# First stage: scores computed from the diagonal on and the rest transposed, x^T loaded, x split by three engines

**Trace summary.** The page is one execution under the profiler, slowest core; times in us unless marked ns, Lnnn a source line. Parts: engine busy times, 40 slices in busy tenths (PEclk is TensorE's granted clock), DMA queues, the critical chain, the costliest instruction groups (busy, mean ns, idle before and its releaser), DMA issues.

```text
span 1652.0 us, 22026 instructions
## 1 busy us (share of the span) xinstructions
PE 1498.8 (91%) x7332; PEld 1214.2 (73%) x7332; DVE 1048.3 (63%) x2091; ACT 789.7 (48%) x1506; POOL 733.4 (44%) x914
## 2 busy tenths in 40 slices
PE   4999996995899999999999998579899999999996
PEld 3777775874687877778787876467688888888885
DVE  4698846874888888888888778545424334234233
ACT  1333334644877878687878777321212222222121
POOL 3486742663444545454545445213243333333331
PEclk9999997997999999999999999889999999999998
DMA  4121102224000202020202020222110110100100
GB/s 152 52 102 51 50 1 71 76 89 141 1 1 1 77 1 77 2 77 1 77 1 77 1 96 1 83 96 90 33 51 1 51 51 0 51 32 18 51 26 26
DMA packets 41797, 80.00 MB, mean 48 GB/s; under 512 B 2416, under 2 KB 3440, under 8 KB 41712
## 3 DMA queue, kind: packets, MB, share of 16 engines
q1 hardware_dynamic: 41712, 78.93, 13.7%
HBM read 53.75 MB, written 25.17 MB: 48 GB/s over the span
## 4 chain that ended last, share of the span: by engine, by line
PE 57%; DVE 10%; POOL 4%; issue 3%; ACT 3%; DMA 1%; SPq 0%; POOLq 0%; DVEq 0%; ACTq 0%
PE f_inner L57 22%; PE g_side L1381 12%; PE f_down L1792 9%; PE g_score L57 5%; PE g_turned L1401 5%; DVE g_ptl L1305 2%; PE g_output L1427 2%; PE g_output L1429 2%; DVE g_neg_max L1291 2%; DVE f_wl L1716 1%; POOL g_prob L1016 1%; PE f_inner L1764 1%; POOL g_power L990 1%; DVE g_q L1220 1%; ACT g_pth L1167 1%
## 5 line engine op out<-in xcount | busy, mean ns | idle before, releaser
L1016 POOL TENSOR_SCALAR g_prob<-g_prob,g_inv_sum 128x512 f32<-128x512 f32 x256 | 178.7, 698 | 308.4 <-DVE g_inv_sum L1296 308.4
L57 PE MATMUL f_inner<-f_xth,f_wh 128*128 128x512 f32 x704 | 281.3, 400 | 15.8 <-DVE f_wl L1716 12.7
L57 PE MATMUL f_inner<-f_xtl,f_wh 128*128 128x512 f32 x704 | 279.5, 397 | 0.0
L1685 DVE SCALAR_TENSOR_TENSOR f_hidden<-f_inner,f_inner_scale,f_silu 128x512 f32<-128x512 f32 x88 | 66.0, 750 | 313.8 <-PE f_inner L57 313.8
L1574 POOL TENSOR_TENSOR f_hl<-f_hidden,f_hh 128x512 fp32r<-128x512 f32 x88 | 128.1, 1456 | 296.8 <-DVE f_hh L1691 296.8
L1626 ACT ACTIVATE f_silu<-f_inner,f_inner_scale 128x512 f32<-128x512 f32 x88 | 60.7, 690 | 413.8 <-PE f_inner L57 413.8
L1291 DVE TENSOR_REDUCE g_neg_max<-g_score 128x1 f32<-128x512 f32 x256 | 175.4, 685 | 83.9 <-PE g_score L57 82.7
L1125 ACT ACTIVATE g_prob<-g_score,g_neg_max 128x512 f32<-128x512 f32 x256 | 177.0, 691 | 96.9 <-DVE g_neg_max L1291 94.7
L1305 DVE TENSOR_TENSOR g_ptl<-g_turned,g_pth 128x512 fp32r<-128x512 f32 x256 | 173.8, 679 | 15.6 <-ACT g_pth L1167 13.6
L1401 PE MATMUL g_turned<-identity,g_prob 128*128 128x128 f32 x1024 | 155.2, 274 | 27.1 <-DVE g_ptl L1305 27.0
L57 PEld LDWEIGHTS f_inner<-f_xth,f_wh 128*128 128x128 f32 x704 | 133.1, 189 | 54.6 <-DVE f_wl L1716 17.5
(11 more groups left out here) (200 smaller groups left out, 3460.3 us busy)
## 6 DMA issues: line engine op xcount, KB each, us to landing
x_resident<-x SPq DMA_DIRECT2D x8, 1024.0 KB, 7.0
x_mixed<-x_resident SPq DMA_DIRECT2D x8, 1024.0 KB, 4.4
x_pair<-x_mixed SPq DMA_DIRECT2D x8, 1024.0 KB, 7.8
g_res<-x_mixed SPq DMA_DIRECT2D x8, 1024.0 KB, 6.1
x_attended<-g_res SPq DMA_DIRECT2D x8, 1024.0 KB, 5.1
x_pair<-x_attended SPq DMA_DIRECT2D x8, 1024.0 KB, 5.7
factor<-factors SPq DMA_DIRECT2D x7, 1024.0 KB, 5.2
out<-x_pair SPq DMA_DIRECT2D x7, 1024.0 KB, 4.3
```

What stands on the lines that cost most here:

```text
L57: last = nc.tensor.matmul(out, lhsT, rhs, start=(n == 0), stop=(n == len(pairs) - 1))
L1016: nc.gpsimd.tensor_scalar(prob[:, at, :], prob[:, at, :], inv_sum[:, at:at + 1], 1.0, ALU.mult, ALU.mult).then_inc(prob_ready, 1)
```

**Timings so far.**

| what | value |
|---|---|
| median of 3 runs | 1653.04 us (1651.66 to 1653.26) |
| the profiled execution: its own time / its span | 1653.88 us / 1652.0 us |
| busy over the span: PE, DVE, ACT, POOL | 1498.8, 1048.3, 789.7, 733.4 us |
| mean granted TensorE clock | 0.969 of full speed |
| DMA over the span | 80.00 MB, mean 48 GB/s |

**Task.**

```python
# first block: column attention on the normalised x
xn = layernorm(x)
scores = einsum('bci,bcj->bij', xn, xn)          # 512 x 512 a batch, symmetric
weights = softmax(scores, axis=-1)
context = einsum('bij,bcj->bci', weights, xn)
x = x + layernorm(context)
# then
x = x + layernorm(layernorm(x) @ sum(factors) / sqrt(8) + bias)
x = x + layernorm(grouped_attention(layernorm(x)))
x = x + layernorm(gated_ffn(layernorm(x)))
```

**Modification.**

- Score tile t is multiplied only from column 128 t on. ScalarE copies the part right of the diagonal block of tiles 0 to 2 to SBUF, and TensorE transposes those blocks into the left part of the later tiles.
- x^T comes as a new input, laid out outside the kernel, and is loaded per batch. It is not normalised: a row's scale and shift drop out in the normalising of the context, where `eps` is multiplied by the row's variance plus `eps` (`raw_eps`). TensorE no longer transposes x.
- GpSimd computes `x * rs`, ScalarE the high part `x * rs + shift` rounded to fp32r, VectorE `(x * rs + shift) - high` in one operation. The normalised x is no longer stored.
- The factors are summed by an accumulating DMA that GpSimd issues, in place of a VectorE addition.
- The output's statistics and scales are made per half (two tiles), four `normed` buffers stand for two, all batches are written out in place of loops, and the order of the work on every engine is new.

```diff
-        xn = sb("xn", [P, 2, T, N])
+        scaled = sb("scaled", [P, T, N])
+        xt = sb("xt", [P, T, N])
...
-        normed = sb("normed", [P, 2, N])
-        factor = sb("factor", [P, T, N])
+        upper = [sb(f"upper{t}", [P, N - (t + 1) * P]) for t in range(T - 1)]
+        normed = sb("normed", [P, 4, N])
...
+            def load_half(b, h):
+                if b > 0:
+                    sp.wait_ge(xtl_ready, (b - 1) * T + 2 * h + 2)
+                sp.dma_start(xt[:, 2 * h:2 * h + 2, :],
+                             rows_of(xt_in, b)[:, 2 * h:2 * h + 2, :]).then_inc(xt_loaded[h], 16)
...
             def scales_of(b):
-                wait_alone(pool, s, stats, b + 1)
+                pool.wait_ge(stats, b + 1)
+                nc.gpsimd.tensor_scalar(raw_eps[:, b % T, :], mv[:, :, 1], EPS, EPS, ALU.add, ALU.mult)
                 row_scales(nc, s, pool, mv, ve[:, :], rs[:, :], shift[:, :], s.minus_half[:, :],
                            pool_step, b * 2).then_inc(scales, 1)
...
-            def lo_of(b, p, t):
-                pool.wait_ge(xh_ready, b * T + t + 1)
-                nc.gpsimd.tensor_tensor(xl[:, p, t, :], xn[:, p, t, :], xh[:, p, t, :].bitcast(F32),
-                                        ALU.subtract).then_inc(xl_ready, 1)
-
-            def normalise(b, p, t):
-                wait_alone(pool, s, inv_ready, b * T + t + 1)
+            def scaled_x(b, tiles):
+                if tiles[0] == 0:
+                    pool.wait_ge(scales, b + 1)
+                for t in tiles:
+                    if b > 0:
+                        pool.wait_ge(xl_ready, (b - 1) * T + t + 1)
+                    nc.gpsimd.tensor_scalar(scaled[:, t, :], s.x[:, b * T + t, :], rs[:, t:t + 1], 1.0,
+                                            ALU.mult, ALU.mult).then_inc(scaled_ready, 1)
+
+            def probabilities(b, p, t):
...
+            def output_scales(b, h):
+                half = slice(2 * h, 2 * h + 2)
+                pool.wait_ge(ostats, b * 2 + h + 1)
+                nc.gpsimd.tensor_tensor(ove[:, half], omv[:, half, 1], raw_eps[:, b % T, half], ALU.add)
+                nc.gpsimd.tensor_scalar(oshift[:, half], omv[:, half, 0], -1.0, None, ALU.mult).then_inc(opool, 1)
+                pool.wait_ge(opool, b * 4 + h * 2 + 1)
+                nc.gpsimd.tensor_tensor(ors[:, half], ove[:, half], s.minus_half[:, half], ALU.pow).then_inc(opool, 1)
+                pool.wait_ge(opool, b * 4 + h * 2 + 2)
+                nc.gpsimd.tensor_tensor(oshift[:, half], oshift[:, half], ors[:, half], ALU.mult).then_inc(oscales, 1)
...
+            def add_factor(b):
+                if b == 1:
+                    pool.wait_ge(factor_loaded, 16)
+                else:
+                    pool.wait_ge(factor_summed, (b - 1) * 16)
+                nc.gpsimd.dma_start(s.factor_sum[:, :, :], rows_of(factors, b),
+                                    accum_op=ALU.add).then_inc(factor_summed, 16)
...
+            def body(b, p, first, last):
+                if not first:
+                    add_factor(b)
+                if b >= 2:
+                    output_scales(b - 2, 1)
+                    add(b - 2, 0)
+                    add(b - 2, 1)
+                    add(b - 2, 2)
+                probabilities(b, p, 0)
+                if last:
+                    following.row_scales(nc, s, pool)
+                else:
+                    scales_of(b + 1)
+                probabilities(b, p, 1)
                 if not last:
-                    for t in range(T):
-                        lo_of(b + 1, 1 - p, t)
-
-            over_batches_two_behind(pool, body)
-            output_scales(B - 2)
-            for t in range(T):
+                    scaled_x(b + 1, (0, 1, 2))
+                probabilities(b, p, 2)
+                if not last:
+                    scaled_x(b + 1, (3,))
+                if not first:
+                    output_scales(b - 1, 0)
+                probabilities(b, p, 3)
+                if b >= 2:
+                    add(b - 2, 3)
...
+            def hi_of_xn(b, p, t):
+                if t == 0:
+                    act.wait_ge(scales, b + 1)
+                    if b >= 2:
+                        act.wait_ge(scored, (b - 1) * T)
+                nc.scalar.activation(xh[:, p, t, :], s.x[:, b * T + t, :], ACT.Identity, bias=shift[:, t:t + 1],
+                                     scale=rs[:, t:t + 1]).then_inc(xh_ready, 1)
+
+            def copy_upper(b, t):
+                act.wait_ge(scored, b * T + t + 1)
+                nc.scalar.copy(upper[t][:, :], score[t % 2][:, (t + 1) * P:]).then_inc(copied, 1)
...
+            def hi_of_xt(b, p, t):
+                if t % 2 == 0:
+                    act.wait_ge(xt_loaded[t // 2], b * 16 + 16)
+                if t == 0 and b >= 2:
+                    act.wait_ge(ctx_ready, (b - 1) * T)
+                nc.scalar.copy(xth[:, p, t, :], xt[:, t, :]).then_inc(xth_ready, 1)
+
+            def hi_of_prob(b, p, g):
+                act.wait_ge(turn_ready, b * T + g + 1)
+                nc.scalar.copy(pth[:, p, :, block_at(g)], blocks_of(turned[g % 2][:, :])).then_inc(hi_ready, 1)
...
+            def body(b, p, first, last):
+                hi_of_xt(b, p, 0)
+                hi_of_xt(b, p, 1)
+                copy_upper(b, 0)
+                if not first:
+                    hi_of_prob(b - 1, 1 - p, 2)
+                    hi_of_prob(b - 1, 1 - p, 3)
+                if b >= 2:
+                    norm(b - 2, 2)
+                exp(b, p, 0)
+                copy_upper(b, 1)
+                if b >= 2:
+                    norm(b - 2, 3)
+                exp(b, p, 1)
+                copy_upper(b, 2)
+                if not last:
+                    hi_of_xn(b + 1, 1 - p, 0)
+                exp(b, p, 2)
+                if not last:
+                    hi_of_xn(b + 1, 1 - p, 1)
+                hi_of_prob(b, p, 0)
+                if not last:
+                    hi_of_xn(b + 1, 1 - p, 2)
+                hi_of_prob(b, p, 1)
+                exp(b, p, 3)
+                if not last:
+                    hi_of_xn(b + 1, 1 - p, 3)
+                if not first:
+                    norm(b - 1, 0)
+                    norm(b - 1, 1)
+                hi_of_xt(b, p, 2)
+                hi_of_xt(b, p, 3)
...
+            def lo_of_xn(b, p, t):
+                dve.wait_ge(scaled_ready, b * T + t + 1)
+                dve.wait_ge(xh_ready, b * T + t + 1)
+                nc.vector.scalar_tensor_tensor(out=xl[:, p, t, :], in0=scaled[:, t, :], scalar=shift[:, t:t + 1],
+                                               in1=xh[:, p, t, :].bitcast(F32), op0=ALU.add,
+                                               op1=ALU.subtract).then_inc(xl_ready, 1)
+
+            def lo_of_xt(b, p, t):
+                dve.wait_ge(xth_ready, b * T + t + 1)
+                nc.vector.tensor_tensor(xtl[:, p, t, :], xt[:, t, :], xth[:, p, t, :].bitcast(F32),
+                                        ALU.subtract).then_inc(xtl_ready, 1)
...
             def maximum(b, p, t):
                 dve.wait_ge(scored, b * T + t + 1)
+                if t < T - 1:
+                    dve.wait_ge(copied, b * (T - 1) + t + 1)
...
+                if b >= 2:
+                    output_stats(b - 2, 3)
                 if not last:
-                    hi_of_xn(b + 1, 1 - p)
-                for t in range(T):
-                    if not first:
-                        output_stats(b - 1, t)
-                    lo_of(b, p, T + t)
-
-            over_batches(dve, body)
-            dve.wait_ge(added, T + 2)
-            following.statistics(nc, dve, [s.x[:, t, :] for t in range(T)])
-            for t in range(T):
+                    tile_stats(b + 1, 0)
+                    tile_stats(b + 1, 1)
+                    tile_stats(b + 1, 2)
+                if not first:
+                    lo_of_prob(b - 1, 1 - p, 2)
+                    lo_of_prob(b - 1, 1 - p, 3)
+                maximum(b, p, 0)
+                if not last:
+                    tile_stats(b + 1, 3)
+                    stats_of(b + 1)
+                if last:
+                    dve.wait_ge(added, T)
+                    following.statistics(nc, dve, [s.x[:, t, :] for t in range(T)])
+                inverse(b, p, 0)
+                maximum(b, p, 1)
+                lo_of_xt(b, p, 0)
+                if not first:
+                    output_stats(b - 1, 0)
+                inverse(b, p, 1)
+                lo_of_xt(b, p, 1)
+                maximum(b, p, 2)
+                if not last:
+                    lo_of_xn(b + 1, 1 - p, 0)
+                inverse(b, p, 2)
+                if not last:
+                    lo_of_xn(b + 1, 1 - p, 1)
+                if not first:
+                    output_stats(b - 1, 1)
+                lo_of_prob(b, p, 0)
+                maximum(b, p, 3)
+                lo_of_prob(b, p, 1)
+                if not last:
+                    lo_of_xn(b + 1, 1 - p, 2)
```

(238 more changed lines are left out.)

87 lines of the change are left out of this document (16 added, 71 removed).

**Effect.** Change in run time: -3.0%.

The changed kernel took 1604.34 us, median of 4 runs (1601.95 to 1605.22), against 1653.15 us for the kernel before on the same chip: ratio 0.9702, 95% interval 0.9686 to 0.9719. It lies inside the range, near its lower end: 48.8 us went, where 32 were forecast.

What follows compares the result with a forecast made beforehand. The prediction took TensorE to bound the first stage: 1653 us less 36 for its work, plus 8 given back, less 3 at the start, about 1622 us. It predicted 1621 us, range 1603 to 1642.

Steps and rivals of the forecast that it cites:

- That TensorE was the bound before: First stage, steady part: TensorE busy 44.40 of 45 us at full clock, so its work sets a batch of 26.1 us.
- 4.5 us less TensorE work a batch: First stage: narrower score products save 3.4 us, ten fewer transposes 1.1 us a batch; 36 us in eight batches.
- GpSimd at 18 us a batch before it issues the accumulating DMA: First stage: GpSimd, 18.4 us a batch before, swaps subtractions for scalings and small steps, about 18 us, fitting in 21.6.
- The 1 us a batch given back for it: First stage: allowance for GpSimd five sixths full in fixed order and score tiles waiting for ScalarE's copy; 8 us in all.
- 3 us at the start: Kernel start: two GpSimd subtractions leave the way to the first score, saving 3 us.
- The way to slower: First stage: chain from score through copy to GpSimd scaling becomes the period, 27.1 us a batch, 1661 us; slower had chance 0.06.
- That VectorE loses more passes than it gains, and so fits: First stage: VectorE loses more passes than it gains, so it can follow at 21.6 us a batch.

**Why the prediction was right in direction and short in size.**

The main cause of the 49 us is two things, and the first needs the second. TensorE's work in a batch fell from 25.31 to 20.92 us, and the new division and order of the other engines' work let TensorE run it without a wait. With the whole new arrangement but TensorE's old amount of work the kernel took 1632.3 us, 21 under before; without the transposes of x, or others in their place, 1622.65; with the scores from the diagonal on as well 1604.3. The scores from the diagonal on put into the old kernel alone brought 4.3 us. A batch with TensorE's old amount of work and no wait left in it took 25.31 us in the new order, and 25.65 in the old one with the factor sum left out.

- **That TensorE was the bound before: wrong.** It was read from a busy time of 44.40 in 45 us, and the batch from that stretch's count of operations, 26.1 us. The old batch lasted 26.72 us, the work in it 25.65 (measured with VectorE's factor sum left out, when no wait is left), and taking 2.7 us of products away left the batch at 26.7, though only 1.4 us of that went into the wait for the copies that this edit adds. VectorE's string of maxima, normalisings, casts and the factor sum, with GpSimd's subtractions behind it, set it: with the factor sum left out the batch fell by 1.07 us in the kernel before, and by 1.6 us (at full clock) in that kernel with the scores from the diagonal on. GpSimd's share in it was not separated. Two lengths lay within 4% of each other, and the busy share showed only one of them.
- **4.5 us less TensorE work a batch: right.** 25.31 to 20.92 is 4.39: 2.7 by the scores and 1.7 by the transposes. Over the stage these brought 29.0 us, not 36: 21.9 in the five middle batches and 4.4 in the last, close to the forecast, but 2.7 in the first two. There TensorE stood still for 5.35 us before the second batch's scores, against 2.96 with the old amount of work, and 6.8 us ran at half clock, against 3.4. A 384-column product was 0.173 us for an estimated 0.171, a 256-column one 0.119 for 0.114, a 128-column one 0.112 for 0.111. The Trainium skill, "TensorE: Matmul & The Clock Gate", section "LDWEIGHTS (loading the stationary operand)", gives a weight load as its columns divided by 1.2, in ns, which is 107 ns for 128. Set against 0.445 ns a column (0.228 us over 512), an estimate from that page's figure: a product with fewer than some 240 columns waits for its weights. The trace agrees: 128 columns took 0.112 us and 256, twice as many, 0.119.
- **GpSimd at 18 us a batch before it issues the accumulating DMA: 1.5 too much.** It was 17.9 us busy with the DMA's issue in it (1.36 us), 16.5 without. That the total came out is luck. **The 1 us a batch given back for it: wrong.** TensorE's waits in a middle batch are nil; GpSimd full to 85% in a fixed order cost nothing: in no middle batch did TensorE wait for what it makes. This is 8 us of the 17 that the forecast was short.
- **What the sum lacked.** With TensorE's work unchanged, the new division and order alone took 20.4 us off the time from the first score to the last context product: 6.7 in the five middle batches, 8.8 in the first two, 4.9 in the last. The forecast priced one batch's steady length and multiplied by eight; five batches have it. A part of the 8.8 and 4.9 is the clock. Before, it fell to 1.2 GHz while TensorE waited (2.28 us up to 39.59, 3.70 us up to 235.32), and 10.3 us of the first two batches and 6.8 of the last ran so, with TensorE busy for 12.0 of them; with the new arrangement and the old amount of work it was 3.4 us, 3.0 of them busy. At that level wide products followed each other in 0.43 us in place of 0.228, so by an estimate from these rows some 4 of the 13.7 us are the clock. What each part of the arrangement took off was not separated.
- **3 us at the start: about right**, the first score came 2.1 us earlier; the way from the last context product to the next stage also fell, by 2.2 us, with the new end of the stage (statistics and scales by halves, another order of the additions), which had no term.
- **The terms together**: 29.0 + 20.4 + 2.1 + 2.2 less 4.0 us in the later stages is 49.7, within rounding the 49.8 by which the two spans differ; the forecast's own terms came to 31 (36 - 8 + 3; its last line has 1621 us where they give 1622). Nothing ties the 4.0 to the change: in eight kernels with the same later stages, the time from the last product of the second stage to the end was 1281.8 to 1289.2 us in no order that follows the edits (1281.8 in the changed kernel with its statistics passes doubled), and 1282.2 and 1285.8 in the two compared here.
- **The way to slower**, a chain of score, copy, transpose, maximum, exponential and scaling as the period: it did not come. From the second batch on the new order puts two groups of transposes or a context tile between a score tile and the next, in which the copy is made. Where nothing stands between, in the first batch, TensorE waited for the copies, and in the old order the same copies held it for 1.4 us a batch:

```profile
22.14 0.33 PE L532 MATMUL score<-identity,upper 128*128 128x128 f32 x1 [0.57 <-ACT upper L317]
...
25.14 0.41 PE L532 MATMUL score<-identity,upper 128*128 128x128 f32 x2 [0.55 <-ACT upper L317]
```

- **That VectorE loses more passes than it gains, and so fits**: right, with little room. Its 17.8 us a batch leave TensorE alone; at 19.9 us (each statistics pass over x doubled) the batch grew from 20.9 to 22.4 us and the kernel to 1609.5.

**What to carry to other kernels.**

Ask whether the bound engine is really bound: look for the waits that repeat in every batch, even of 0.6 us, and follow what released them; when a second engine's string is within a few per cent, a cut on the first is worth almost nothing by itself (4.3 us) and several times that with the other relieved (18.3 us). Price the filling and the emptying batches of a pipeline on their own: here eight batches were not eight times one, and the three batches at the ends gave 20.8 us where the five in the middle gave 28.7. Below 256 columns an fp32r product with new weights gets hardly cheaper (0.119 to 0.112 us), so a triangular score matrix of four tiles saves 31% of the time of its products (7.6 for 10.9 us) and not the 37.5% of its columns, and 25% once the six transposes are paid (0.7 us).

**What the runs showed of the hardware that was not expected.**

- A GpSimd operation on four elements a partition lasted as long as a VectorE addition beside it. With the factor sum on VectorE (134.81 to 137.09 us, both operands in SBUF) GpSimd's `shift` took 2.18 us; with the sum left out the same operation took 0.23. In all six batches in which the two met, `shift` took 2.17 to 2.28 us and ended 0.1 us behind the sum. Without the sum:

```profile
130.46 0.23 POOL L104 TENSOR_SCALAR shift<-mv 128x4 f32<-128x4 f32 x1
```

  So that sum also stood in GpSimd's way for 2 us, which may be a part of what leaving it out gave back; that was not separated. The Trainium skill, "SBUF — State Buffer", section "Who interferes with whom", says that a VectorE instruction with two SBUF inputs contends with a GpSimd instruction that reads SBUF; by that rule, the trace agrees, the small operation waited until the sum was over.
- The granted clock fell in some batches of a steady stretch and not in others, for 1.6 us a time. In the old kernel with the diagonal scores and without the factor sum, TensorE waited 1.40 us in every middle batch but the last (1.32 there). In two of the five the granted clock was at 1.2 GHz for a stretch that began 1.6 to 2 us behind that wait, with wide products 0.43 us apart in place of 0.228, and these batches took 26.61 us; in the other three it stayed at 2.4 GHz, and they took 24.95 to 25.07. So the wait alone does not decide it; what does is open.
